# Gated feed-forward unrolled with its rows held twice; other orders of steps in the last stage, the router and the head of the attention

**Profiler page.** One profiled execution on the slowest core, in us unless ns is written; L12 is line 12 of the kernel. 1 busy time (PEld: TensorE's weight loads), 2 busy tenths in 40 slices (PEclk: granted clock), 3 DMA queues, 4 the chain that ended last, 5 costly groups with the idle time before them and its releaser, 6 DMA issues. The chain is left out here.

```text
span 2687.9 us, 49848 instructions
## 1 busy us (share of the span) xinstructions
PE 2259.9 (84%) x18732; PEld 1740.7 (65%) x18732; DVE 1745.4 (65%) x3229; ACT 1092.4 (41%) x1712; POOL 643.9 (24%) x716
## 2 busy tenths in 40 slices
PE   0799989899989978999968888999888879887655
PEld 0666658755658856999955545888744447776633
DVE  6366665656655566787747775776477766676575
ACT  0344435344444343666614443343234431212454
POOL 2233331212211134142123331001012220001165
PEclk9999999899998897999979998999799998899877
DMA  2111110000001122666411100000000000001000
GB/s 79 46 71 70 70 48 13 13 9 8 8 5 46 44 87 79 216 223 214 148 48 32 31 24 4 4 9 9 19 8 15 15 10 3 2 2 49 1 12 20
DMA packets 41470, 121.95 MB, mean 45 GB/s; under 512 B 5913, under 2 KB 20912, under 8 KB 33009
## 3 DMA queue, kind: packets, MB, share of 16 engines
q1 hardware_dynamic: 32736, 76.19, 8.1%
q0 software_dynamic: 8592, 43.85, 4.8%
HBM read 90.91 MB, written 29.10 MB: 45 GB/s over the span
## 5 line engine op out<-in xcount | busy, mean ns | idle before, releaser
L616 DVE TENSOR_REDUCE a_top<-a_ps_unit 128x4 f32<-128x1024 f32 x128 | 157.0, 1226 | 187.0 <-PE a_ps_unit L758 186.4
L528 ACT ACTIVATE b_probs<-b_ps_unit 128x1024 f32<-128x1024 f32 x128 | 131.2, 1025 | 285.3 <-PE b_ps_unit L776 284.4
L528 ACT ACTIVATE a_probs<-a_ps_unit 128x1024 f32<-128x1024 f32 x128 | 131.7, 1029 | 245.6 <-PE a_ps_unit L780 245.6
L616 DVE TENSOR_REDUCE b_top<-b_ps_unit 128x4 f32<-128x1024 f32 x128 | 156.9, 1226 | 113.3 <-PE b_ps_unit L758 113.1
L776 PE MATMUL b_ps_unit<-b_qk 32*128 32x256 f32 x1024 | 94.0, 436 | 57.4 <-DVE b_top L616 37.1
L429 POOL TENSOR_TENSOR b_o_lo<-b_o_one,b_o_hi 128x256 fp32r<-128x256 f32 x64 | 46.6, 728 | 376.0 <-ACT b_o_hi L534 376.0
L429 POOL TENSOR_TENSOR a_o_lo<-a_o_one,a_o_hi 128x256 fp32r<-128x256 f32 x64 | 47.0, 734 | 326.9 <-ACT a_o_hi L534 326.9
L129 PE MATMUL experts_ps_h<-experts_x_t_hi,w_hi 128*128 128x256 f32 x368 | 108.3, 294 | 10.1 <-DVE experts_x_t_lo L2077 10.1
L637 DVE RECIPROCAL a_o_one<-a_ps_out 128x256 f32<-128x256 f32 x64 | 111.9, 1748 | 6.8 <-PE a_ps_out L814 5.7
L776 PE MATMUL a_ps_unit<-a_qk 32*128 32x256 f32 x1024 | 91.4, 425 | 28.7 <-DVE a_top L616 16.4
L758 PE MATMUL b_ps_unit<-b_qk 32*128 32x256 f32 x1024 | 94.4, 436 | 24.1 <-ACT b_probs L528 22.6
(11 more groups left out here) (529 smaller groups left out, 7626.4 us busy)
## 6 DMA issues: line engine op xcount, KB each, us to landing
regions<-a_zero SPq DMA_DIRECT2D x16, 1024.0 KB, 5.2
late_w_raw_up<-w_up SPq DMA_DIRECT2D x7, 1028.0 KB, 6.5
late_w_raw_down<-w_down SPq DMA_DIRECT2D x7, 1024.0 KB, 5.0
results<-experts_y_out SPq DMA_DIRECT2D x23, 256.0 KB, 4.1
x<-x SPq DMA_DIRECT2D x2, 2048.0 KB, 8.9
raw<-w_f SPq DMA_DIRECT2D x32, 128.0 KB, 2.2
raw<-w_tree SPq DMA_DIRECT2D x16, 256.0 KB, 2.8
raw<-w_swiglu SPq DMA_DIRECT2D x16, 240.5 KB, 2.7
```

The costliest lines, as they stand in the source:

```text
L528: act.activation(probs[t][:, :, :], ps_unit[:, :, S:2 * S], ACT.Exp, scale=scale).then_inc(exped.sem, 1)
L616: dve.tensor_reduce(top[:, i, :].rearrange("p (j r) -> p j r", r=32)[:, :, at_top], ps_unit[:, :, 0:S], AX.X, ALU.max).then_inc(maxed.sem, 1)
```

**Timings so far.**

| what | value |
|---|---|
| median of 3 runs | 2688.86 us (2686.79 to 2692.87) |
| the profiled execution's own time | 2690.43 us |
| its span | 2687.9 us |
| granted TensorE clock, mean | 0.939 of full speed |
| busy: PE / DVE / ACT / POOL | 2259.9 / 1745.4 / 1092.4 / 643.9 us |
| router, first to last work | about 925 to 1045 us |
| gated feed-forward, its rises and falls | 2224 to 2443 us: PE busy 192.02 us, DVE 153.41 us, granted clock 0.94 |
| last stage after its weights are measured | 2562 to 2688 us: PE busy 72.61 us, POOL 76.78 us |

**Computes.**

```python
def _layernorm(x, axis=-1, eps=1e-05):
    m = jnp.mean(x, axis=axis, keepdims=True)
    v = jnp.var(x, axis=axis, keepdims=True)
    return (x - m) / jnp.sqrt(v + eps)

# layer 2, gated feed-forward: H = 256, I = 128, E = 8 experts, top 2, 2 shared units, on 2048 rows
def _swiglu(x, wg, wu, wd):
    g = x @ wg.T
    u = x @ wu.T
    return jax.nn.silu(g) * u @ wd.T
# scores = sigmoid(n @ gate_weight.T); the two highest are kept, divided by their sum, times 2.5;
# x = x + sum over experts of gate * _swiglu(n, ...) + _swiglu(n, ws_gate, ws_up, ws_down), n = _layernorm(x)

# layer 3, last stage: 256 -> 1024 -> 256
def _weight_quant(w):
    scale = 1.0 / jnp.clip(jnp.mean(jnp.abs(w)), 1e-05)
    wq = jnp.clip(jnp.round(w * scale), -1.0, 1.0) / scale
    ...
def _act_quant(x):
    scale = 127.0 / jnp.clip(jnp.max(jnp.abs(x), axis=-1, keepdims=True), 1e-05)
    xq = jnp.clip(jnp.round(x * scale), -128.0, 127.0) / scale
    ...
def _bitlinear(x, w):
    return jnp.einsum('bsi,oi->bso', _act_quant(x), _weight_quant(w))
# x = x + _bitlinear(silu(_bitlinear(n, w_gate)) * _bitlinear(n, w_up), w_down)
```

**Change tried.** In the gated feed-forward the loop over chunks is written out, `x_in` becomes two sets, the two shared units get a fall each that adds into the same bank, the last fall and store of a chunk go behind the next chunk's first rise and split, the store signals each bank of two tiles, and the next chunk's preparation is spread over the units. In the last stage `store` runs two tiles behind instead of one (with four places for `y_unit`), `round_hid` goes ahead of `turn_out`, and the second half of the rise goes ahead of `turn`. In the router GpSimd waits for the normalised rows before it cuts weights, and `place` comes a step earlier. In the attentions the next batch's statistics go ahead of the first maxima, and in the one with returns the first root goes ahead of the second ask.

```diff
@@ -453,8 +453,9 @@
 
             if returns:
                 returns.ask(pool, 0)
+            root(0)
+            if returns:
                 returns.ask(pool, 1)
-            root(0)
...
             flip_low(0)
+            back(1)
+            vary(1)
             if rows:
                 dve.wait_ge(rows_in.sem, rows_in.at(0, len(rows)))
             tops(0, 0, 0)
             tops(0, 0, 1)
             lower(0, 0)
-            back(1)
-            vary(1)
...
             for c in range(NCH):
                 if c + 1 < NCH:
                     root(c + 1)
+                    pool.wait_ge(normed.sem, normed.at(c + 1, 1))
                 fetch.cut(pool, c)
...
-                    if c and f == 5:
+                    if c and f == 4:
                         place(c - 1)
...
+    banks = CK // 2
...
-        x_in = [work.take(f"x_in_{p}", [P, CT, CHUNK], F32R) for p in ("hi", "lo")]
+        x_in = [[work.take(f"x_in_{p}{s}", [P, CT, CHUNK], F32R) for p in ("hi", "lo")] for s in range(2)]
...
-        down.begin(E + 1)
-        stored.begin(E + 1)
+        down.begin(units)
+        stored.begin(banks * (E + 1))
...
             root(0)
-            with pool.Fori(0, NCH - 1) as c:
-                root(c + 1)
+            for c in range(NCH):
+                if c + 1 < NCH:
+                    root(c + 1)
                 fetch.cut(pool, c)
-            fetch.cut(pool, NCH - 1)
 
...
-                act.wait_ge(up.sem, up.at(c, 0))
-                act.activation(x_in[0][:, :, :], ps_t[:, :, :], ACT.Identity).then_inc(shaped.sem, 1)
-
-            def weigh(c):
+                if c >= 2:
+                    act.wait_ge(up.sem, up.at(c - 1, 0))
+                act.activation(x_in[c % 2][0][:, :, :], ps_t[:, :, :], ACT.Identity).then_inc(shaped.sem, 1)
+
+            def take_scores(c):
                 act.wait_ge(scored.sem, scored.at(c, 1))
                 act.activation(scores_t[:, :], ps_t[0:E, 0, :], ACT.Identity).then_inc(judged.sem, 1)
+
+            def grow(c):
                 act.wait_ge(scored.sem, scored.at(c, 2))
                 act.wait_ge(gated.sem, gated.at(c, 0))
                 act.activation(scores[:, :, :].rearrange("p i e -> p (i e)"), ps_t[:, 1, 0:CK * E], ACT.Sigmoid
                                ).then_inc(grown.sem, 1)
 
             def bend(c, n):
+                s = (c * units + n) % 2
                 act.wait_ge(up.sem, up.at(c, 2 * n + 1))
                 act.wait_ge(hid_cut.sem, hid_cut.at(c, 3 * n - 5))
-                act.activation(bent_out[n % 2][:, :], ps_g[n % 2][:, :], ACT.Silu).then_inc(bent.sem, 1)
-
-            def body(c, last):
-                for n in range(1, units):
+                act.activation(bent_out[s][:, :], ps_g[s][:, :], ACT.Silu).then_inc(bent.sem, 1)
+
+            flip_out(0)
+            take_scores(0)
+            for c in range(NCH):
+                more = c + 1 < NCH
+                for n in range(units):
                     bend(c, n)
-                if not last:
-                    flip_out(c + 1)
-                    weigh(c + 1)
-                    bend(c + 1, 0)
-
-            flip_out(0)
-            weigh(0)
-            bend(0, 0)
-            with act.Fori(0, NCH - 1) as c:
-                body(c, False)
-            body(NCH - 1, True)
+                    if c == 0 and n == 0:
+                        grow(0)
+                    if more and n == 5:
+                        flip_out(c + 1)
+                    if more and n == 7:
+                        take_scores(c + 1)
+                    if more and n == 8:
+                        grow(c + 1)
 
...
             def split(c, n):
+                s = (c * units + n) % 2
                 dve.wait_ge(bent.sem, bent.at(c, n + 1))
                 dve.wait_ge(up.sem, up.at(c, 2 * n + 2))
-                one = hid_one[n % 2]
-                hi, lo = hid[n % 2]
-                dve.tensor_tensor(one[:, :], ps_u[n % 2][:, :], bent_out[n % 2][:, :], ALU.mult
-                                  ).then_inc(hid_cut.sem, 1)
+                one = hid_one[s]
+                hi, lo = hid[s]
+                dve.tensor_tensor(one[:, :], ps_u[s][:, :], bent_out[s][:, :], ALU.mult).then_inc(hid_cut.sem, 1)
                 dve.wait_ge(hid_cut.sem, hid_cut.at(c, 3 * n + 1))
-                dve.wait_ge(down.sem, down.at(c, max(n - 1, 0)))
+                dve.wait_ge(down.sem, down.at(c, n - 1))
                 dve.tensor_copy(hi[:, :], one[:, :]).then_inc(hid_cut.sem, 1)
                 dve.wait_ge(hid_cut.sem, hid_cut.at(c, 3 * n + 2))
                 dve.tensor_tensor(lo[:, :], one[:, :], hi[:, :].bitcast(F32), ALU.subtract).then_inc(hid_cut.sem, 1)
@@ -2684,42 +2692,40 @@
...
-                if n < E:
-                    dve.wait_ge(down.sem, down.at(c, n + 1))
-                    for i in range(CK):
-                        t = c * CK + i
-                        last = dve.scalar_tensor_tensor(kit.x[:, t, :], ps_y[:, i, :], gates[:, t, n:n + 1],
-                                                        kit.x[:, t, :], ALU.mult, ALU.add)
-                else:
-                    dve.wait_ge(down.sem, down.at(c, E + 1))
-                    x = kit.x[:, bass.ds(c * CK, CK), :]
-                    last = dve.tensor_tensor(x, ps_y[:, :, :], x, ALU.add)
-                last.then_inc(stored.sem, 1)
-
-            def body(c, last):
-                for n in range(1, units):
-                    split(c, n)
-                    if n <= E:
-                        store(c, n - 1)
-                    if not last and n == 2:
-                        vary(c + 1)
-                    if not last and n == 4:
-                        norm(c + 1)
-                if not last:
-                    flip_out(c + 1)
-                store(c, E)
-                if not last:
-                    split(c + 1, 0)
-                    gate(c + 1)
+                dve.wait_ge(down.sem, down.at(c, n + 1 if n < E else units))
+                for g in range(banks):
+                    ts = slice(c * CK + 2 * g, c * CK + 2 * g + 2)
+                    if n < E:
+                        for i in range(2 * g, 2 * g + 2):
+                            t = c * CK + i
+                            last = dve.scalar_tensor_tensor(kit.x[:, t, :], ps_y[:, i, :], gates[:, t, n:n + 1],
+                                                            kit.x[:, t, :], ALU.mult, ALU.add)
+                    else:
+                        last = dve.tensor_tensor(kit.x[:, ts, :], ps_y[:, 2 * g:2 * g + 2, :], kit.x[:, ts, :], ALU.add)
+                    last.then_inc(stored.sem, 1)
 
             vary(0)
             norm(0)
-            flip_out(0)
-            split(0, 0)
-            gate(0)
-            with dve.Fori(0, NCH - 1) as c:
-                body(c, False)
-            body(NCH - 1, True)
+            flip_low(0)
+            for c in range(NCH):
+                more = c + 1 < NCH
+                for n in range(units):
+                    split(c, n)
+                    if c and n == 0:
+                        store(c - 1, E)
+                    if c == 0 and n == 0:
+                        gate(0)
+                    if 1 <= n <= E:
+                        store(c, n - 1)
+                    if more and n == 1:
+                        vary(c + 1)
+                    if more and n == 3:
+                        norm(c + 1)
+                    if more and n == 5:
+                        flip_low(c + 1)
+                    if more and n == units - 1:
+                        gate(c + 1)
+            store(NCH - 1, E)
 
         @block.tensor
         def _(pe):
...
             def rise(c, n):
+                s = (c * units + n) % 2
+                if n == 0:
+                    pe.wait_ge(cut.sem, cut.at(c, 1))
                 pe.wait_ge(bent.sem, bent.at(c, n - 1))
...
             def fall(c, n):
-
-                last_unit = n if n < E else units - 1
-                pe.wait_ge(hid_cut.sem, hid_cut.at(c, 3 * last_unit + 3))
-                pe.wait_ge(stored.sem, stored.at(c, n))
+                s = (c * units + n) % 2
+                w = w_down + n * C if n < E else s_down + (n - E) * C
+                pe.wait_ge(hid_cut.sem, hid_cut.at(c, 3 * n + 3))
                 for i in range(CK):
-                    for t in range(1 if n < E else CT):
-                        w = w_down + n * C if n < E else s_down + t * C
-                        last = product(pe, ps_y[:, i, :], [h[:, i * P:(i + 1) * P] for h in hid[(n + t) % 2]],
-                                       kit.weights(w, C), t == 0, n < E or t == CT - 1)
+                    if n <= E and i % 2 == 0:
+                        pe.wait_ge(stored.sem, stored.at(c, banks * (n - 1) + i // 2 + 1))
+                    last = product(pe, ps_y[:, i, :], [h[:, i * P:(i + 1) * P] for h in hid[s]], kit.weights(w, C),
+                                   n <= E and i % 2 == 0, n != E and i % 2 == 1)
```

(64 more changed lines are left out.)

**Forecast.** Each touched stage was taken as bound by the order of work between engines, not an engine's total; 2688.9 - 19 - 15 - 7 - 1 = 2647 us, between 2623 and 2669 us.

**Outcome.** The kernel now needs 2.3% less time.

The kernel after takes 2626.12 us (median of 4 runs, 2622.68 to 2633.12) against 2689.84 us for the kernel before, run beside it. The ratio is 0.9766, with a 95% interval of 0.9743 to 0.979: 2.3% faster. The profiled execution took 2622.68 us, with a span of 2620.2 us and a mean granted clock of 0.951.

A forecast was written before the change was run, and what follows sets the result against it.

The forecast's parts named there:

- Gated feed-forward: Gated feed-forward: about half of TensorE's 25.4 us waits goes, 13 us, plus 6 us from the clock: 19 us.
- stalls of instruction fetch: Gated feed-forward: written-out loop stalls and gating holds up chunks, losing 25 us; kernel 2699 us, chance of slower 0.02.
- Last stage: Last stage: gather and turn-out leave the chain that delays the hidden row; 1 us less for 15 tiles, 15 us.
- Router: Router: normalising no longer runs beside GpSimd's weight cut, freeing 2.5 us in each of three chunks, 7 us.
- Heads of the attentions: Attention heads: root before the second ask costs 1 us, earlier statistics give 1 to 3 us; counted as 1 us.

**Why the prediction was right in its range, and where its terms missed.**

The kernel became 2.3% faster, from 2689.8 to 2626.1 us, within the forecast of 2623 to 2669 us, but 21 us below its 2647 us, near the range's end. The main cause is the new order of steps in the gated feed-forward, with its rows held twice: the new function alone, in the kernel before, took the time from 2692.2 to 2657.8 us, and its stage from 229.8 to 197.6 us with the same 1101 matmuls. Against the 67.7 us between the two profiled executions the forecast of 42 us misses 26 us: 13 us in the feed-forward, 13 us in the heads of the attentions, 1 us in the router, and 2 us too many in the last stage.

**Gated feed-forward: 19 us forecast, 32.2 us measured.** The mechanism, idle of TensorE at chunk ends while VectorE splits and gates, was right. The term that missed is its size: 13 of the 25.4 us of waits were to go, and 22.5 us went; 6 us were to come back from the clock, and TensorE's busy time for the same matmuls fell by 9.4 us (201.15 to 191.78 us), with half-clock time from 27.8 to 10.4 us. Idle time fell by 22.8 us in all, which with the 9.4 us makes the 32.2 us. Of the rewritten part alone, from the first rise to the end of the last fall, 36.3 us went (216.9 to 180.6 us). These are the waits of TensorE in the kernel before around one chunk's turn, each followed in brackets by its idle time:

```profile
2274.68 0.38 PE L129 MATMUL swiglu_ps_y<-w_hi,swiglu_hid_hi 128*128 128x256 f32 x1 [2.05 <-DVE swiglu_hid_lo L2681]
2289.51 0.38 PE L129 MATMUL swiglu_ps_y<-w_hi,swiglu_hid_hi 128*128 128x256 f32 x1 [2.80 <-DVE swiglu_hid_lo L2681]
2297.22 0.39 PE L129 MATMUL swiglu_ps_y<-w_hi,swiglu_hid_hi 128*128 128x256 f32 x1 [1.75 <-DVE x L2691]
2306.30 0.38 PE L129 MATMUL swiglu_ps_y<-w_hi,swiglu_hid_hi 128*128 128x256 f32 x1 [0.45 <-DVE x L2691]
```

The first is the shared fall that needs both last units at once; separate falls leave 0.6 us of it. The next are the new chunk's first falls behind cutting, store, split and gating on VectorE. The forecast counted the waits behind the gating and at the stage's end as staying; of those behind the later chunks' gating 0.4 us is left, of the first chunk's 4.3 us 1.9 us, of the last fall's 2.0 us 0.6 us. Put back alone, from first rise to last fall, the last fall ahead of the next rise cost 3.2 us and the late gating 6.1 us; both together cost 14.6 us, 195.1 us. With the old order only written out it took 212.5 us; what makes these 17.4 us, the shared fall as one, the single set of rows that is cut at the chunk's turn and the store's one signal, wasn't run apart.

**The clock in that stage.** In the kernel before it fell six times between first rise and last fall, each time in or within 1.6 us behind one of the eight waits of 2.0 to 3.1 us; in the kernel after it stood at full speed from 2202 us to 2386 us, behind the last fall. With both steps put back it fell behind two of three waits of 2.3 us. With each alone the longest wait was 1.4 us, and the clock stayed up. One of the six, before and after it came:

```profile
2275.97 0.19 PEld L131 LDWEIGHTS swiglu_ps_y<-w_hi,swiglu_hid_lo 128*128 128x128 f32 x1
...
2276.45 0.33 PEld L131 LDWEIGHTS swiglu_ps_y<-w_hi,swiglu_hid_lo 128*128 128x128 f32 x1
```

So the clock followed the waits. But it is a small part of the gain: idle matmuls put into the old pauses cut half-clock time from 27.8 to 14.8 us between first rise and last fall and left that part at 217.2 us against 216.9 us and the whole time as it was (ratio 0.9993 [0.9972, 1.0014]), and the old order with 13.7 us at half clock, in another kernel, took 214.9 us, 2.0 us less for 14.1 us less at half clock; at that rate all 27.8 us are worth some 4 us, an estimate. VectorE's row of steps sets the pace there, and only the order changes what TensorE waits for.

**The loop written out.** The forecast feared stalls of instruction fetch as the way to a slower kernel. Writing the loops out in the old order made the whole kernel 8 us faster (2692.2 to 2684.3 us, ratio 0.9968 [0.9954, 0.9983]), and 2 to 4 us of it lie between first rise and last fall (212.5 us against 214.9 and 216.9 us in two kernels with the loop). The fear of stalls was unfounded; a small gain, which the forecast left out, goes with the loop, and how much of the 8 us isn't shown. The other 32 us of the 36.3 us are the new order's, with its second set of rows.

**Last stage: 15 us forecast, 13.0 us measured.** The step was that VectorE's wait for the gather, ahead of the store, made the next hidden row late. It holds. VectorE's waits ahead of the store, first before and then after (us in total, times, longest):

```profile
DVE x L3407 <- PE ternary_ps_y L3478: 37.6, 16, 6.5
```

```profile
DVE x L3413 <- PE ternary_ps_y L3485: 9.0, 3, 5.3
```

With the store one tile behind again, and the other two moves kept, they were 58.0 us and the stage went from 114.3 to 144.7 us, 17 us worse than the 127.3 us before. So without the store's move the other two, where the gather also comes later and the granted clock is 0.63, cost 17 us; what the store's gives without them wasn't run. The pace came to 6.0 us a tile instead of 5.7, from 6.85 us over all 16 passes; the 6.72 us read from one pair of tiles was a little low. Every second pass of GpSimd still waits 2 to 3 us for its row.

**Router: 7 us forecast, 8.3 us measured.** The step was that normalising beside GpSimd's weight cut is slow. The normalising instructions, first those before, then those after (minimum, median and maximum in ns):

```profile
L1573 DVE TENSOR_SCALAR late_n_all<-x,router_mean_var,router_rstd x16: 408/693/1444, 922.7 to 994.7; 128x256 f32<-128x256 f32 x16
```

```profile
L1575 DVE TENSOR_SCALAR late_n_all<-x,router_mean_var,router_rstd x16: 407/408/416, 923.8 to 988.2; 128x256 f32<-128x256 f32 x16
```

None is slowed any more, and four take 1.39 us instead of 3.99 us, in each of three chunks. The Trainium skill (GPSIMD Engine Reference, Specifications) says that GpSimd's SBUF interfaces are shared with VectorE, with contention where a VectorE instruction runs in a 2-port performance mode or has two SBUF inputs. The trace agrees that the two engines hinder each other: 1444 ns at most beside GpSimd's cut against 416 ns without it; the mode isn't seen in it. That the term came so near is in part luck: of the 7.8 us that the normalising instructions gave back, TensorE's waits for the hidden unit fell by only 4.8 us, from 19.4 to 14.6 us, and 3.3 us more are its busy time, with 8.3 us less at half clock. The router was not run alone, nor the last stage's moves in the kernel before; their times come from the traces. The old router took 130.2 to 131.0 us in the five kernels that keep it, the new one 121.6 to 122.9 us in six; which of its two moves gave it isn't shown.

**Heads of the attentions: 1 us forecast, 13.8 us in the two traces.** This term, the gain of the earlier statistics, failed. The forecast had the root ahead of the second ask cost 1 us and the earlier statistics give 1 to 3 us. The first part is about right: the memset that TensorE awaits comes 25.4 us behind the experts' last rise instead of 23.9 us. The second is wrong. In the first 16-wide attention of the kernel before, VectorE's timeline shows the returned rows and the statistics between two maxima, and TensorE's shows the pause that they make:

```profile
1386.10 1.79 DVE L1345 SCALAR_TENSOR_TENSOR x<-late_back,late_back_share,x 128x256 f32<-128x256 f32 x4
1388.03 0.75 DVE L578 BATCH_NORM_STATS2 b_stats<-x 128x6 f32<-128x256 f32 x2
...
1389.29 1.22 DVE L616 TENSOR_REDUCE b_top<-b_ps_unit 128x4 f32<-128x1024 f32 x1
```

```profile
1390.62 1.24 PE L776 MATMUL b_ps_unit<-b_qk 32*128 32x256 f32 x8 [2.25 <-issue]
```

In the kernel after the same instruction waits 0.58 us:

```profile
1379.56 0.71 PE L777 MATMUL b_ps_unit<-b_qk 32*128 32x256 f32 x8 [0.58 <-issue]
```

Its eight matmuls take 0.71 us there and 1.24 us before, because the clock was at half speed there from 1385.3 to 1395.5 us; it had been up since 1381.9 us and fell ahead of the pause, as the eight matmuls before it show:

```profile
1383.07 0.71 PE L758 MATMUL b_ps_unit<-b_qk 32*128 32x256 f32 x8 [0.47 <-issue]
...
1385.65 1.24 PE L758 MATMUL b_ps_unit<-b_qk 32*128 32x256 f32 x8
```

In the three other kernels with the old order the pause took 3.43 us, and the clock fell in it or right behind it; in all seven with the new order it stayed up there. Over this attention TensorE's busy time fell from 256.0 to 248.6 us for the same 2342 matmuls, while its idle time did not fall. With the statistics moved and nothing else, the whole kernel went from 2692.2 to 2683.9 us and this attention to 312.4 us, against 318.5 to 320.7 us in kernels with the old order. The forecast had priced the 3 us on VectorE and not the slow clock around it. Of the second attention's 7.7 us most can't be claimed for the change: with its old order it took between 322.7 and 329.8 us in four kernels, and with the new one 321.4 to 324.2 us in seven.

**What to carry to other kernels.**

Look for the turn of a loop first: list each wait of the busiest engine around one turn, with who ended it, and ask for each what independent work could stand ahead of it. Two such covers can stand in for each other, so put them back singly and together before calling one worthless: 6.1 and 3.2 us alone were 14.6 us together here. Measure the stretch that was rewritten by itself: a stage time that includes the next stage's first matmuls showed 2.0 us for the 6.1 us, because the clock there happened to differ. A store that waits for a matmul belongs one step further behind on an in-order engine that has the next tile's head to make.

**What the runs showed of the hardware that was not expected.**

An untouched stage moved by 7 us between kernels (322.7 to 329.8 us), with 27 to 51 us of it at half clock; the kernel before alone ranged from 2683.94 to 2701.76 us in 25 runs on one chip. The feed-forward with few pauses repeated within 0.1 us (200.8 us twice, 197.5 to 197.6 us in three kernels), the one with many did not (229.8 and 231.9 us). In its old order, waits of 2.0 to 3.1 us went with a fall of the clock in six of eight cases, and those up to 1.8 us with none. And a wrong order can hold most of a stage at the lower clock: with the store one tile behind and the turn-out late, 107 of the last stage's 144.7 us were at half clock, a granted clock of 0.63.
